# Expert tiles of a cross-attention and mixture-of-experts kernel: the low half of w1 made on VectorE instead of POOL

**Trace summary.** The page is one execution under the profiler, slowest core; times in us unless marked ns, Lnnn a source line. Parts: engine busy times, 40 slices in busy tenths (PEclk is TensorE's granted clock), DMA queues, the critical chain, the costliest instruction groups (busy, mean ns, idle before and its releaser), DMA issues.

```text
span 401.4 us, 8211 instructions
## 1 busy us (share of the span) xinstructions
PE 353.8 (88%) x2463; PEld 327.6 (82%) x2464; DVE 334.4 (83%) x693; ACT 176.4 (44%) x362; POOL 258.3 (64%) x255
## 2 busy tenths in 40 slices
PE   7899999999897995991999999999999999997950
PEld 7788688687694995991999989989899899986950
DVE  4548688697999999889789899999998999999750
ACT  1434565564255773523256444544445344540220
POOL 3460614648276888584586777867787678878541
PEclk9999999999999998797799999999999999998966
DMA  8960435346245420223533213321222112210200
GB/s 278 385 217 30 131 133 187 109 174 191 78 135 153 165 82 2 82 69 94 107 53 55 40 13 53 53 40 36 27 48 47 32 15 37 42 17 12 28 11 0
DMA packets 25820, 34.70 MB, mean 86 GB/s; under 512 B 2976, under 2 KB 22336, under 8 KB 25792
## 3 DMA queue, kind: packets, MB, share of 16 engines
q0 software_dynamic: 7664, 12.67, 15.2%
q1 hardware_dynamic: 13776, 17.48, 13.4%
q10 hardware_dynamic: 4352, 4.20, 3.6%
HBM read 22.17 MB, written 12.56 MB: 87 GB/s over the span
## 4 chain that ended last, share of the span: by engine, by line
PE 27%; POOL 23%; DVE 22%; issue 15%; DMA 7%; POOLq 2%; ACT 1%; SPq 1%; DVEq 0%; ACTq 0%
POOL w1lo L427 9%; PE banks L1181 7%; POOL out L474 5%; DVE hidden_lo L998 5%; POOL y_gated L465 4%; DVE hidden_hi L996 3%; PE banks L1156 3%; PE banks L1204 3%; DMA out<-y_gated,tokens_tile 2%; POOL rows_by_expert L414 2%; DVE row_shift L1053 2%; DVE table_f L899 1%; PE banks L1369 1%; PE banks L1370 1%; PE banks L1371 1%
## 5 line engine op out<-in xcount | busy, mean ns | idle before, releaser
L996 DVE CAST hidden_hi<-hidden 128x512 fp32r<-128x512 f32 (+1 forms) x76 | 101.8, 1340 | 1.6 <-ACT hidden L636 1.5
L427 POOL TENSOR_TENSOR w1lo<-w1raw,w1hi 128x1024 fp32r<-128x1024 f32 x38 | 99.2, 2872 | 3.2 <-ACT w1hi L614 2.8
L1369 PE MATMUL banks<-w2hi,hidden_hi 128*128 x280 | 81.4, 291 | 12.6 <-DVE y_shifted L1007 9.6
L1370 PE MATMUL banks<-w2lo,hidden_hi 128*128 x280 | 81.4, 291 | 0.0
L1371 PE MATMUL banks<-w2hi,hidden_lo 128*128 x280 | 81.2, 290 | 0.0
L1353 PE MATMUL banks<-xhat_hi,w1hi 128*128 128x256 f32 x256 | 74.5, 291 | 7.4 <-POOL w1lo L427 6.2
L636 ACT ACTIVATE hidden<-banks,b_tile 128x256 f32<-128x256 f32 x128 | 53.5, 472 | 55.6 <-PE banks L1355 45.1
L1354 PE MATMUL banks<-xhat_lo,w1hi 128*128 128x256 f32 x256 | 73.0, 285 | 0.0
L1355 PE MATMUL banks<-xhat_hi,w1lo 128*128 128x256 f32 x256 | 72.9, 285 | 0.0
L474 POOL DMA_INDIRECT out<-y_gated,tokens_tile x35 | 56.7, 1620 | 15.3 <-issue 15.3
L1369 PEld LDWEIGHTS banks<-w2hi,hidden_hi 128*128 128x128 f32 x280 | 55.5, 198 | 13.2 <-issue 13.2
(11 more groups left out here) (216 smaller groups left out, 671.1 us busy)
## 6 DMA issues: line engine op xcount, KB each, us to landing
rows_in<-rows_by_expert SPq DMA_DIRECT2D x16, 261.0 KB, 2.8
w1raw<-in_L_ffn_w POOLq DMA_DIRECT2D x4, 1024.0 KB, 6.3
w_stage<-in_L_ffn_w ACTq DMA_DIRECT2D x16, 256.0 KB, 3.2
x_ring<-in_x SPq DMA_DIRECT2D x4, 512.0 KB, 5.6
ctx_ring<-in_ctx SPq DMA_DIRECT2D x4, 512.0 KB, 4.6
residual_ring<-in_x SPq DMA_DIRECT2D x4, 512.0 KB, 8.1
out<-residual_ring SPq DMA_DIRECT2D x4, 512.0 KB, 2.6
rows_by_expert<-blank_row SPq DMA_DIRECT2D x6, 261.0 KB, 3.1
```

The costliest lines, as they stand in the source:

```text
L427: nc.gpsimd.tensor_tensor(w1lo[:, r, c, :], w1raw[:, bass.ds(e, 1), c, :].rearrange("p a h -> p (a h)"), w1hi[:, r, c, :].bitcast(F32), AL ...
L996: v.tensor_copy(hhi[:, r, two, 0:n], hs[:, two, 0:n]).then_inc(s_hhi, 1)
L1369: mm(dst, hh, whi, start=(h == 0), stop=False)
L1370: mm(dst, hh, wlo, start=False, stop=False)
```

**Starting point.**

| | before |
|---|---|
| median of 3 runs, us | 402.97 |
| lowest to highest, us | 402.25 to 405.91 |
| span of the profiled execution, us | 401.4 |
| TensorE busy, us | 353.8 (88%) |
| VectorE busy, us | 334.4 (83%) |
| POOL busy, us | 258.3 (64%) |
| ScalarE busy, us | 176.4 (44%) |
| L427, POOL, w1lo, 38 pieces, mean ns | 2872 |
| L996, VectorE, cast, 76 pieces, mean ns | 1340 |
| L998, VectorE, subtraction, 76 pieces, mean ns | 838 |

**Task.**

```python
xf = x.reshape(-1, Dx)
logits = xf @ wr + br
topk_vals, topk_idx = jax.lax.top_k(logits, K)
gates = jax.nn.softmax(topk_vals, axis=-1)
h = jax.nn.gelu(jnp.einsum('nd,edh->enh', xf, w1) + b1[:, None, :], approximate=False)
y = jnp.einsum('enh,ehd->end', h, w2) + b2[:, None, :]
...
y_sel = jnp.take_along_axis(yt, topk_idx[:, :, None], axis=1)
...
out = jnp.einsum('nk,nkd->nd', gates, y_sel - c_sel + c_sum[None, None, :])
```

**Modification.** The subtraction of w1 for tiles 2 to 18 moves from POOL's program to VectorE's, after `split_h` of the tile before and ahead of `shift_y`. Tiles 0 and 1 stay on POOL. POOL's calls of `add_rows` are put in a plain loop.

```diff
@@ -416,13 +416,11 @@
                             in_=pay[:, r, i, :], in_offset=None, bounds_check=ROWS - 1,
                             oob_is_err=True).then_inc(s_scat[r], 16)
 
-            def split_w1(t, r, first=False):
-                if first and t == 0:
+            def split_w1(t, r):
+                if t == 0:
                     pool.wait_ge(s_table, 1)
                 e = pool.value_load(table[0:1, 0, bass.ds(t, 1)], min_val=0, max_val=E - 1)
                 pool.wait_ge(s_w1hi, 2 * t + 2)
-                if not first:
-                    pool.wait_ge(s_h, HC * (t - 1))
                 for c in range(DC):
                     nc.gpsimd.tensor_tensor(w1lo[:, r, c, :], w1raw[:, bass.ds(e, 1), c, :].rearrange("p a h -> p (a h)"),
                                             w1hi[:, r, c, :].bitcast(F32), ALU.subtract).then_inc(s_w1lo, 1)
@@ -448,7 +446,7 @@
                         fold_ctx(b + 2)
                     load_w1(b + 2)
                 if b == B - 1:
-                    split_w1(0, 0, True)
+                    split_w1(0, 0)
                     scatter(b - 1, (0,))
                 rsqrt(b, mv2, vare2, rstd2, nmr2, s_mv2, s_rstd2, s_xhat)
                 if 0 < b < B - 1:
@@ -477,29 +475,18 @@
                         compute_op=ALU.add).then_inc(s_add, 16)
 
             def tile(t, r, turn):
-                split_w1(t + 1, 1 - r)
-                add_rows(t - 1, 1 - r)
-
-
-            split_w1(1, 1, True)
+                add_rows(t, r)
+
+            split_w1(1, 1)
             scatter(B - 2, (1,))
-            split_w1(2, 0)
-            split_w1(3, 1)
             scatter(B - 1)
 
             pool.wait_ge(s_scat[0], 16 * 2 * NI * (B // 2))
             pool.wait_ge(s_x1out, 16 * B)
             add_rows(0, 0, True)
-            split_w1(4, 0)
             pool.wait_ge(s_scat[1], 16 * 2 * NI * (B // 2))
-            add_rows(1, 1)
-            add_rows(2, 0)
-            pool.wait_ge(s_table, 2)
-            in_pairs(pool, tile, 4, ND - 2)
-            tile(ND - 1, (ND - 1) % 2, (ND - 1) // 2)
-            for t in range(ND + 1, NT):
-                split_w1(t, t % 2)
-            for t in range(ND - 1, NT):
+            in_pairs(pool, tile, 1, ND - 1)
+            for t in range(ND, NT):
                 add_rows(t, t % 2)
             pool.wait_ge(s_add, 16 * chunks(NT))
 
@@ -998,6 +985,14 @@
                     v.tensor_tensor(hlo[:, r, two, 0:n], hs[:, two, 0:n], hhi[:, r, two, 0:n].bitcast(F32),
                                     ALU.subtract).then_inc(s_hlo, 1)
 
+            def split_w1(t, r):
+
+                e = dve.value_load(table[0:1, 0, bass.ds(t, 1)], min_val=0, max_val=E - 1)
+                dve.wait_ge(s_w1hi, 2 * t + 2)
+                for c in range(DC):
+                    v.tensor_tensor(w1lo[:, r, c, :], w1raw[:, bass.ds(e, 1), c, :].rearrange("p a h -> p (a h)"),
+                                    w1hi[:, r, c, :].bitcast(F32), ALU.subtract).then_inc(s_w1lo, 1)
+
             def shift_y(t, first=False):
                 e = dve.value_load(table[0:1, 0, bass.ds(t, 1)], min_val=0, max_val=E - 1)
                 for s in slots(t):
@@ -1035,6 +1030,7 @@
                     shift_y(t - 1)
                 split_h(t, r)
                 if edge != "last":
+                    split_w1(t + 1, 1 - r)
                     shift_y(t - 1)
                 pass_meta(t, r)
 
@@ -1114,6 +1110,7 @@
             split_x(2, 0)
             route(B - 1)
             split_h(1, 1, True)
+            split_w1(2, 0)
             for q in range(2):
                 dve.wait_ge(s_scat[q], 16 * 2 * NI * (B // 2 - q))
             shift_y(0, True)
@@ -1122,6 +1119,7 @@
             split_x(3, 1)
             second_table()
             split_h(2, 0)
+            split_w1(3, 1)
             shift_y(1)
             pass_meta(2, 0)
             tile(3, 1, 1)
```

**Effect.** Faster: a run takes 4.3% less time than it did.

| | before | after |
|---|---|---|
| median, us (4 executions each) | 404.38 | 386.31 |
| lowest to highest, us | 402.25 to 405.91 | 383.14 to 388.01 |
| span of the profiled execution, us | 401.4 | 384.7 |

The kernel became faster: the ratio is 0.957, 95% interval 0.951 to 0.964.

A forecast was written before the change was run, and what follows sets the result against it. The prediction took TensorE to become the bound once POOL's pairs no longer held VectorE. Gains of 8.5 us in the whole tiles, 1.5 at the start and 4 at the tail summed to 14 us: 389 us, between 381 and 397.

The forecast's parts named there:

- The pair holds a VectorE instruction: Expert tiles: a VectorE cast meeting POOL's subtraction pair lasts 5.52 us; removing the pairs removes holds of about 5.1 us per tile.
- VectorE gets slack and TensorE becomes the bound: Expert tiles: VectorE takes on 2.4 us of subtractions, still gains some 2.7 us per tile, and TensorE sets the pace.
- 8.5 us from the twelve whole tiles: Twelve whole tiles from the fourth on: 8.5 us gained, from TensorE's idle share of 6.3%, 0.8 us per tile.
- Net 1.5 us at the start: Start: the 8.7 us wait for shifted rows goes, new waits for tiles 2 and 3's low halves come; net gain 1.5 us.
- Net 4 us at the tail: Tail: the 10.47 us hold goes, but the low half of tile 18 comes later; net gain 4 us.
- The rival, that the low half comes too late in each tile: Low half after TensorE's preceding second layer: 1 us in each of fifteen tiles, no gain, 418 us; slower by over 1%: 0.04.

**Why the prediction was right, and where its terms were off.**

The main cause: POOL's pairs of 128x1024 subtractions held up VectorE, one instruction for 5.5 us in each tile, and without them the whole tiles run at TensorE's pace. Per whole tile the kernel went from 12.83 to 11.91 us, 11.0 of the 16.7 us. Two runs show that holding VectorE is by itself enough for such a loss, and that a busy POOL is not: with a pair of 128x896 subtractions that nobody reads put back on POOL, the low half still made on VectorE, the kernel took 437.2 us; with 128x1 additions in its place, and POOL busier than before the change, it took 386.6. That the loss of the kernel before came by this way, and not also by the low half's place in POOL's queue, is read from its trace (second point below).

- **"The pair holds a VectorE instruction": right.** The casts of the gelu's output, which themselves were not changed, went from 1340 to 443 ns on average. The Trainium skill, page "SBUF — State Buffer", section "Who interferes with whom", states that VectorE and GpSimd (POOL) share one pair of SBUF ports as an exclusive lock, that a VectorE cast can enter a mode that needs this pair, and that a VectorE instruction with two SBUF inputs contends with a GpSimd one that reads SBUF. This case's traces agree for both: a cast of 0.42 us lasted 5.52 beside POOL's 5.30, and a subtraction of 0.69 us lasted 3.75 beside the 2.70 of a single 128x896 subtraction put on POOL.
- **How a hold reached TensorE.** Before, the loop was this: POOL's pair ended at 262.62 us and the held cast at 262.92; its subtraction and the shift followed until 264.4, POOL needed until 270.10 to gate and add the rows, and there its next pair began, with TensorE's next first product behind it. TensorE's direct waits for the low half (6.2 us in all) were the last link of that loop. The prediction named the hold and the waits but not the loop. Its rows in the kernel before:

  ```profile
  262.75 0.38 PE L1353 MATMUL banks<-xhat_hi,w1hi 128*128 128x256 f32 x1 [0.93 <-POOL w1lo L427]
  264.49 0.61 POOL L465 TENSOR_TENSOR y_gated<-y_shifted,gates_tile 128x256 f32<-128x256 f32 x1 [1.87 <-DVE y_shifted L1007]
  270.10 2.98 POOL L427 TENSOR_TENSOR w1lo<-w1raw,w1hi 128x1024 fp32r<-128x1024 f32 x1
  ```

  From pair to pair (257.32 to 270.10) the loop took 12.78 us, 1.87 of them POOL's wait for the held VectorE. An estimate from these rows: without that wait the loop takes 10.9 us, less than TensorE's 11.91, so by this estimate POOL's queue alone would not have held TensorE back.
- **"VectorE gets slack and TensorE becomes the bound": right.** VectorE's two subtractions were put at 2.4 us and took 2.36. In a window of 25 us VectorE is busy for 18.74 us, where it was 23.31, and TensorE for all of it. With POOL's pairs cut to 8 columns and nothing added to VectorE, the twelve whole tiles took 142.9 us, as they do in the changed kernel.
- **"8.5 us from the twelve whole tiles": too small, 11.0 measured.** The term was TensorE's idle share of one window of the kernel before, 6.3%, or 0.8 us of a tile. Twelve tiles of that are 9.7 us, and the step down to 8.5 had no reason given. The rest is how idle time is read: a matmul counts as busy for 0.28 us while the next starts after 0.12, so each gap looks shorter than it is. The count of matmuls in 25 us is the better reading: 194 before, 211 after, 8% apart.
- **"Net 1.5 us at the start": too small, 4.5 before tile 4 measured.** The prediction named the wait of 8.7 us for the shifted rows that goes, and the new waits for the low halves of tiles 2 and 3, which came out at 5.3 and 4.2 us. It left out a second wait of the kernel before, in which TensorE stood for VectorE's held work ahead of tile 2:

  ```profile
  PE banks L1329 <- DVE xhat_lo L977: 4.9, 1, 4.9
  ```

  The two old waits are 13.6 us, the two new ones 9.5: 4.1 of the 4.5 us. The low clock after the waits cost about as much in both kernels: a product takes 5.9 to 6.0 us at the full clock; those behind the old waits took 7.4 and 8.6 us (granted clock 0.50 from 190 to 196 us), those behind the new ones 8.5 and 7.5.
- **"Net 4 us at the tail": too large, 1.6 measured.** The hold of 10.47 us went, but it had reached TensorE only in part: within this stretch TensorE had waited 2.5, 0.9 and 3.0 us. The low half of tile 18, now behind the split of tile 17, made it wait 3.5 us, and a wait of 1.9 us came near the end. The low clock followed the wait of 3.5 us (granted 0.67 from 358 to 362 us), and the half tile's product took 5.5 us; with the pairs cut to 8 columns and nothing added to VectorE it took 4.0.
- **The rival, that the low half comes too late in each tile: it did not come true, by about 1.3 us.** One 128x896 subtraction of 2.70 us per tile put on POOL, read by nobody, used that margin up and brought the kernel back to 403.2 us.

The three errors of size cancel in part, which is luck: 14 us foretold, 16.7 measured between the profiled executions. The larger figure beside them was not foretold: taking the pairs away without making the low half anywhere else brings the kernel to 370.2 us, so that the addition to VectorE gives back 16 us, all of it before tile 4 and in the three half tiles at the tail, where VectorE and not TensorE sets the pace.

What stays open is how fast the kernel before would be with POOL making the low half and holding nobody. The 10.9 us above are an estimate: no run here parts POOL's long SBUF subtraction from the hold.

**What to carry to other kernels.**

When a VectorE instruction lasts ten times its usual length, look at what POOL does in the same microseconds before counting it as work. If the lengths agree, the POOL instruction costs what it holds up, and moving it to VectorE can lower VectorE's busy time. Price a move by the order in the engine's queue and not by its idle share: here 2.4 us of added work were free where the low half had 1.3 us to spare, and cost 16 us in the few tiles where it had none.

**What the runs showed of the hardware that was not expected.**

- A hold can outlast one instruction of POOL. In the expert tiles two pieces back to back held one cast for 5.52 us, and in the tail four held one subtraction for 10.47 us. But VectorE sometimes gets in between two pieces, as before tile 2 in the kernel before (VectorE, then POOL):

  ```profile
  156.11 1.96 DVE L1055 TENSOR_TENSOR row_shift<-row_shift,c_sum 128x1024 f32<-128x1024 f32 x1
  148.29 4.76 POOL L427 TENSOR_TENSOR w1lo<-w1raw,w1hi 128x1024 fp32r<-128x1024 f32 x2
  154.61 5.66 POOL L427 TENSOR_TENSOR w1lo<-w1raw,w1hi 128x1024 fp32r<-128x1024 f32 x2 [1.56 <-ACT w1hi L614]
  ```

  The VectorE instruction takes 1.23 us alone. It ended at 158.07 us, 1.1 us after the first piece of POOL's second pair (156.99) and well before the pair's end (160.27), and this pair took 0.9 us more than the one before it. What decides between the two cases no run shows.
- To begin first did not save VectorE. By the profile's times, which are rough for POOL, the cast held beside the pair that nobody reads began at 264.15 us and the pair at 264.44; the subtraction held for 10.47 us began at 359.82 and POOL's pieces at 360.07.
- Tiny instructions are held too: four additions of 128x4 lasted 5.86 us beside a pair, and 0.75 us without one.
- A reduction on VectorE is not held: with the low halves of tiles 2 and 3 made by POOL again, the one over 128x1024 in SBUF took 1.98 us, all of it within a pair (155.44 to 161.43 us), and in the changed kernel, without one, 1.98 as well. The same section of "SBUF — State Buffer" in the Trainium skill says that reductions never contend on this chip; the two numbers agree.
- POOL's gating of 128x256 takes 0.61 us for the first half of a tile and about 1.2 for the second. The second begins before POOL's own indirect DMA ahead of it has ended (266.95 against 267.52 us), so the longer time alone is no sign of a hold by VectorE. In two tiles it took 1.73 us, beside VectorE's casts and subtractions; whether these held it no run shows.
- A wait of TensorE often costs more than its length, as the clock is low behind it. After the wait of 5.3 us the next product took 8.5 us, after 4.2 us 7.5, and without a wait 6.0; after the waits of about 1 us before the change it took 6.0 as well. In between it varies: with the unread pair on POOL, waits of 2.1 to 3.2 us were followed by 7.5 us in nine tiles and by 6.0 in two.
